# Three score banks, one turn bank, and router logits with tokens on the partitions

### Which function is being tuned?

```python
def ref(x, ctx, Wr, br, W1, W2, Ws1, Ws2):
    x = x + attention(layernorm(x), ctx, ctx)      # softmax(q k / sqrt(8)) v, 4 query heads to a key head
    xf = layernorm(x).reshape(-1, 256)
    s = sigmoid(xf @ Wr.T + br)                    # 32 experts in 8 groups of 4
    sg = s.reshape(T, 8, 4)
    top_g = top_k(top_k(sg, 2)[0].sum(-1), 4)[1]   # 4 groups, by the sum of their two best
    idx = top_k(where(in_groups(top_g), sg, 0), 6)[1]
    w = take(s, idx); w = 2.5 * w / w.sum(-1)
    moe = sum over experts e of gate[e] * (square(relu(xf @ W1[e].T)) @ W2[e].T)
    return x + moe + square(relu(xf @ Ws1.T)) @ Ws2.T
```

### What does the change do?

Second-pass scores go through banks 2, 3 and 6 in turn. Turned queries and turned shifts share bank 4, and each turn waits until all earlier ones are copied out. From the third sequence on, the next queries are turned after score 4 and not after score 5, and ScalarE copies them between the weights 4 and 5. The router's matmuls take the tokens as the weights and the router's 64 columns (high and low part) as the moving operand, so that the logits stand with tokens on the partitions: 16 matmuls of 64 columns for a half take the place of 4 of 512 columns, a copy by ScalarE and 4 turns with a folding matrix. VectorE adds the two parts and the bias. It takes the first half's scores before the last sequence's denominators, and its group scores before the last splits of the turned tokens. The loop of ScalarE's attention, which ran once, is written out.

```diff
...
@@ -164,8 +163,9 @@
         att_out = ps[:, 5, :].rearrange("p (n w) -> p n w", w=VW)[:, :, 0:KVH * (HD + 1)] \
             .rearrange("p n (h e) -> p h n e", h=KVH)
         SCORE_BANKS = (0, 1, 7)
+        WEIGHT_BANKS = (2, 3, 6)
         EARLY_BANK = (4, 7, 6, 5)
-        XT_BANK = (0, 1, 2, 0)
+        XT_BANK = (0, 1, 2, 3)
         LOGIT_BANK = (0, 1)
 
 
...
@@ -326,6 +326,13 @@
 
         @block.tensor
         def _(pe):
+            turned = [0, 0]
+
+            def turn_bank_free():
+
+                wait_reuse(pe, t1_copied, turned[0])
+                wait_reuse(pe, t2_copied, turned[1])
+
             def queries(b, p, f):
 
                 if f == 0 and isinstance(b, int) and b < DIRECT:
@@ -333,13 +340,14 @@
                     pe.wait_ge(q_first_ready[p], b // 2 + 1)
                 elif f == 0:
                     pe.wait_ge(q_split_ready, b - DIRECT + 1)
-                wait_reuse(pe, t1_copied, FILLS * b + f)
+                turn_bank_free()
                 cols = qsplit[p][:, :, :, :].rearrange("p h t d -> p (h t d)")
                 for g in range(GROUP):
                     at = (GROUP * f + g) * QROWS
                     last = pe.matmul(ps[0:QROWS, 4, g * P:(g + 1) * P], cols[:, at:at + QROWS], ident_r[:, :],
                                      start=True, stop=True)
                 last.then_inc(t1_done, 1)
+                turned[0] += 1
 
             def scores(b, p, n):
 
@@ -358,20 +366,21 @@
             def turn_shift(b, half):
 
                 pe.wait_ge(shift_ready, KVH * b + half + 1)
-                wait_reuse(pe, t2_copied, KVH * b + half)
+                turn_bank_free()
                 for g in range(GROUP):
-                    last = pe.matmul(ps[0:SROWS, 6, g * P:(g + 1) * P],
+                    last = pe.matmul(ps[0:SROWS, 4, g * P:(g + 1) * P],
                                      shift_split[:, half, g, :, :].rearrange("p r k -> p (r k)"), ident_r[:, :],
                                      start=True, stop=True)
                 last.then_inc(t2_done, 1)
+                turned[1] += 1
 
             def shifted_scores(b, p, n):
 
                 half, k = divmod(n, KV4)
                 if k == 0:
                     pe.wait_ge(t2_copied, KVH * b + half + 1)
-                wait_reuse(pe, probs_ready, KV * b + n - 1)
-                pe.matmul(ps[:, 2 + n % 2, :], k_pad[p][0:KROWS, half, k, :],
+                wait_reuse(pe, probs_ready, KV * b + n + 1 - len(WEIGHT_BANKS))
+                pe.matmul(ps[:, WEIGHT_BANKS[(KV * b + n) % len(WEIGHT_BANKS)], :], k_pad[p][0:KROWS, half, k, :],
                           qT[p][0:KROWS, half, :, :].rearrange("p g q -> p (g q)"), start=True, stop=True).then_inc(st_done, 1)
 
             def values(b, p, half):
@@ -411,7 +420,7 @@
                         turn_shift(b - 1, 1)
                     if late and n == 3:
                         turn_values(b - 2)
-                    if more and n == (KV - 3 if b >= EVEN else KV - 2):
+                    if more and n == (KV4 if b >= EVEN else KV - 2):
                         queries(b + 1, 1 - p, 0)
                     if n == (KV - 2 if more else KV - 3):
                         turn_shift(b, 0)
@@ -449,22 +458,16 @@
 
             def router(h):
 
-                toks = slice(h * HALF, (h + 1) * HALF)
                 pe.wait_ge(xT_ready, 2 * (h + 1))
-                k = 0
-                for c in range(C):
-                    for xt in (xT_hi, xT_lo):
-                        last = pe.matmul(ps[0:2 * EXPERTS, LOGIT_BANK[h], :], wr_parts[:, c, :, :].rearrange("p s e -> p (s e)"),
-                                         xt[:, c, toks], start=k == 0, stop=k == 2 * C - 1)
-                        k += 1
-                last.then_inc(logitT_done, 1)
-
-            def turn_logits(h):
-
-                pe.wait_ge(logitT_ready, h + 1)
-                for b in range(B // 2 * h, B // 2 * (h + 1)):
-                    last = pe.matmul(ps[:, 3, b * EXPERTS:(b + 1) * EXPERTS], logitT[:, b * P:(b + 1) * P], fold[:, :],
-                                     start=True, stop=True)
+                for m in range(B // 2):
+                    b = B // 2 * h + m
+                    k = 0
+                    for c in range(C):
+                        for xt in (xT_hi, xT_lo):
+                            last = pe.matmul(ps[:, LOGIT_BANK[h], m * 2 * EXPERTS:(m + 1) * 2 * EXPERTS],
+                                             xt[:, c, b * P:(b + 1) * P], wr_parts[:, c, :, :].rearrange("p s e -> p (s e)"),
+                                             start=k == 0, stop=k == 2 * C - 1)
+                            k += 1
                 last.then_inc(logit_done, 1)
 
             def layer1(i, j, h, between=None):
@@ -558,14 +561,13 @@
             values(last_b, 1, 1)
             layer1(0, -2, 0, between=lambda: turn_values(last_b))
             pe.wait_ge(fold_loaded, 16)
-            turn_logits(0)
             layer1(0, -1, 0)
             turn_tokens(2)
             turn_tokens(3)
             pe.wait_ge(t2_copied, KVH * B)
             layer1(0, 0, 0)
             router(1)
-            layer1(0, -2, 1, between=lambda: turn_logits(1))
+            layer1(0, -2, 1)
             pe.wait_ge(att_ready, B)
             layer1(0, 1, 0)
             for j in range(1 - SHARED, AHEAD - SHARED):
...
@@ -650,7 +652,7 @@
                     if n % KV4 == 0:
                         wait_reuse(eng, pv_done, KVH * b - 1 + n // KV4)
                     eng.wait_ge(st_done, KV * b + n + 1)
-                    eng.activation(probs[:, n, :], ps[:, 2 + n % 2, :], ACT.Exp, scale=SOFTMAX_SCALE).then_inc(probs_ready, 1)
+                    eng.activation(probs[:, n, :], ps[:, WEIGHT_BANKS[(KV * b + n) % len(WEIGHT_BANKS)], :], ACT.Exp, scale=SOFTMAX_SCALE).then_inc(probs_ready, 1)
 
             def values_of(b):
 
@@ -686,10 +688,13 @@
                     direct_hi(b + 1, 1 - p, 2)
                 if guess:
                     guess_of(3, 1, slice(0, B // 2))
-                weights_of(b - 1, range(4, 6))
+                weights_of(b - 1, range(4, 5))
+                if more and not early:
+                    copy_queries(b + 1, 1 - p, 0)
+                weights_of(b - 1, range(5, 6))
                 if middle is not None:
                     q_hi_of(middle)
-                if more:
+                if more and early:
                     copy_queries(b + 1, 1 - p, 0)
                 weights_of(b - 1, range(6, 7))
                 if rounded is not None:
...
@@ -819,19 +823,13 @@
                 bs = slice(B // 2 * h, B // 2 * (h + 1))
                 eng.wait_ge(logit_ready, h + 1)
                 eng.activation(expz[:, bs, :], logit[:, bs, :], ACT.Exp, scale=-1.0).then_inc(expz_ready, 1)
-
-            def logitT_of(h):
-
-                eng.wait_ge(logitT_done, h + 1)
-                eng.activation(logitT[:, h * HALF:(h + 1) * HALF], ps[0:2 * EXPERTS, LOGIT_BANK[h], :], ACT.Copy) \
-                   .then_inc(logitT_ready, 1)
 
             weights_of(B - 1, range(0, 2))
             values_of(B - 2)
             weights_of(B - 1, range(2, 3))
             copy_shift(B - 1, 1)
             weights_of(B - 1, range(3, KV))
-            logitT_of(0)
+            expz_of(0)
             values_of(B - 1)
             w1_hi_of(0, 0)
             w1_hi_of(0, 1)
@@ -841,9 +839,7 @@
             relu_half_of(1, 0)
             xT_hi_of(2)
             xT_hi_of(3)
-            expz_of(0)
             relu_half_of(2, 0)
-            logitT_of(1)
             expz_of(1)
             relu_half_of(0, 1)
             relu_half_of(3, 0)
...
@@ -1143,31 +1139,24 @@
                 dve.tensor_copy(xT_hi[:, :, 2 * n * P:2 * (n + 1) * P].rearrange("p c (m t) -> p m c t", m=2),
                                 ps[:, XT_BANK[n], :].rearrange("p (m c t) -> p m c t", m=2, c=C)).then_inc(xT_hi_ready, 1)
 
-            tokens(0, B // 2, 1)
-            denominators(B - 2)
-            divide(B - 2)
-            for n in range(2):
-                xT_hi_of(n)
-                xT_lo_of(n)
-            statistics(B - 2)
-            denominators(B - 1)
-            divide(B - 1)
-            residual(B - 1)
-            statistics(B - 1)
-            normalise(B // 2, B, 2)
-            xT_lo_of(2)
-            xT_lo_of(3)
-
-            def group_scores(h):
+            def scores(h):
 
                 bs = slice(B // 2 * h, B // 2 * (h + 1))
                 gs = slice(B // 2 * ROUTE_GROUPS * h, B // 2 * ROUTE_GROUPS * (h + 1))
+                parts = ps[:, LOGIT_BANK[h], 0:B * EXPERTS].rearrange("p (b s e) -> p b s e", b=B // 2, s=2)
                 dve.wait_ge(logit_done, h + 1)
-                dve.tensor_tensor(logit[:, bs, :], ps[:, 3, 0:B * EXPERTS].rearrange("p (b e) -> p b e", b=B)[:, bs, :],
-                                  br[:, :].unsqueeze(1).to_broadcast([P, B // 2, EXPERTS]), ALU.add).then_inc(logit_ready, 1)
```

(78 more changed lines are left out.)

### What did one profiled run look like?

One profiled execution on the slowest core, in us unless ns is written; L12 is line 12 of the kernel. 1 busy time (PEld: TensorE's weight loads), 2 busy tenths in 40 slices (PEclk: granted clock), 3 DMA queues, 4 the chain that ended last, 5 costly groups with the idle time before them and its releaser, 6 DMA issues.

```text
span 288.7 us, 4460 instructions
## 1 busy us (share of the span) xinstructions
PE 278.6 (96%) x1348; PEld 206.0 (71%) x1348; DVE 188.2 (65%) x323; ACT 193.0 (67%) x311; POOL 119.5 (41%) x183
## 2 busy tenths in 40 slices
PE   8889899999997999999999999999999999999996
PEld 6554455655545777788888888888888888888885
DVE  3699998888858694665456456446545645648953
ACT  4799788877853455595765766666576576669820
POOL 2767688653261182462333323323233332332610
PEclk9999999999999899999999999999999999999999
DMA  5920000000021003655443443534544444590103
GB/s 167 241 82 3 1 1 2 0 0 2 0 76 37 0 18 73 232 202 182 135 145 132 159 132 124 179 119 136 164 127 145 145 146 135 171 327 24 54 2 145
DMA packets 16576, 30.08 MB, mean 104 GB/s; under 512 B 2384, under 2 KB 11472, under 8 KB 16432
## 3 DMA queue, kind: packets, MB, share of 16 engines
q1 hardware_dynamic: 16416, 29.69, 31.9%
q10 hardware_dynamic: 144, 0.20, 0.2%
HBM read 28.70 MB, written 1.18 MB: 103 GB/s over the span
## 4 chain that ended last, share of the span: by engine, by line
PE 80%; DVE 13%; ACT 2%; issue 2%; SPq 1%; DMA 1%; ACTq 0%; DVEq 0%
PE ps L485 29%; PE ps L517 28%; PE ps L385 4%; PE ps L374 4%; PE ps L354 4%; DVE shift L981 4%; PE ps L526 3%; PE ps L340 1%; PE ps L535 1%; PE ps L394 1%; PE ps L457 1%; PE ps L363 1%; DVE ln_rstd L931 1%; DMA consts<-consts_in 1%; DVE xn L943 1%
## 5 line engine op out<-in xcount | busy, mean ns | idle before, releaser
L1229 DVE TENSOR_TENSOR act<-probs,gate_bc 128x1024 f32<-128x1024 f32 x27 | 33.7, 1247 | 65.9 <-ACT probs L730 65.9
L1347 POOL TENSOR_TENSOR w_lo<-w_raw,w_hi 128x256 fp32r<-128x256 f32 x32 | 31.4, 982 | 58.1 <-ACT w_hi L708 58.1
L1353 POOL TENSOR_TENSOR w_lo<-w_raw,w_hi 128x256 fp32r<-128x256 f32 x34 | 30.9, 911 | 51.7 <-ACT w_hi L717 48.8
L485 PE MATMUL ps<-xT_hi,w_hi 128*128 128x512 f32 x128 | 51.2, 400 | 0.0
L485 PE MATMUL ps<-xT_lo,w_hi 128*128 128x512 f32 x128 | 50.6, 396 | 0.0
L485 PE MATMUL ps<-xT_hi,w_lo 128*128 128x512 f32 x128 | 50.6, 395 | 0.0
L1238 DVE TENSOR_TENSOR act_lo<-act,act_hi 128x1024 fp32r<-128x1024 f32 x28 | 48.2, 1723 | 0.0
L517 PE MATMUL ps<-act_hi,w_hi 128*128 128x512 f32 x120 | 47.1, 393 | 0.2 <-DVE act_lo L1238 0.2
L517 PE MATMUL ps<-act_lo,w_hi 128*128 128x512 f32 x120 | 47.0, 392 | 0.0
L981 DVE TENSOR_REDUCE shift<-ps 128x4 f32<-128x512 f32 x64 | 42.7, 681 | 6.6 <-PE ps L354 6.2
L517 PE MATMUL ps<-act_hi,w_lo 128*128 128x512 f32 x120 | 46.7, 389 | 0.0
(11 more groups left out here) (169 smaller groups left out, 412.1 us busy)
## 6 DMA issues: line engine op xcount, KB each, us to landing
gate_bc<-gate_scratch SPq DMA_DIRECT2D x28, 512.0 KB, 3.6
w_raw<-w_in SPq DMA_DIRECT2D x68, 128.0 KB, 2.1
v_all<-v_in SPq DMA_DIRECT2D x1, 1024.0 KB, 9.9
krep<-gate_scratch SPq DMA_DIRECT2D x2, 512.0 KB, 4.5
k_parts<-gate_scratch SPq DMA_DIRECT2D x2, 512.0 KB, 9.2
x_all<-x_in SPq DMA_DIRECT2D x1, 768.0 KB, 5.5
out<-x_all SPq DMA_DIRECT2D x3, 256.0 KB, 2.1
krep<-krep_in SPq DMA_DIRECT2D x4, 144.0 KB
```

The source lines that it names most:

```text
L485: last = pe.matmul(ps[:, bank, :], w[:, c, :], xt[:, c, toks], start=k == 0, stop=k == 3 * C - 1)
L1229: dve.tensor_tensor(act[p][:, :], hid[:, slot, :], gates, ALU.mult).then_inc(act_done, 1)
L1347: pool.tensor_tensor(lo[:, :, :], w1_raw[j % 2][:, :, :], hi[:, :, :].bitcast(F32), ALU.subtract) \
L1353: pool.tensor_tensor(lo[:, :, :], w2_raw[j % 2][:, :, :], hi[:, :, :].bitcast(F32), ALU.subtract) \
```

### What were the times without the change?

| | before |
|---|---|
| median of 3 runs | 289.93 us |
| lowest and highest | 289.17, 291.39 us |
| the profiled execution's own time | 290.53 us |
| its span | 288.7 us |
| TensorE matmul busy | 278.6 us (96%) |
| VectorE busy | 188.2 us (65%) |
| ScalarE busy | 193.0 us (67%) |
| GpSimd busy | 119.5 us (41%) |
| TensorE in the chain that ended last | 80% |

### What did the forecast say?

The prediction took TensorE to bound the kernel nearly everywhere; 1.5 + 0.6 - 0.3 - 0.8 - 0.3 = 0.7 us gained gave 289.2 us, expected between 287.0 and 291.6 us.

### What happened to the run time?

The edit cost 1.0% of the run time.

The changed kernel took 294.04 us, the median of 22 runs (292.12 to 297.98), against 290.85 us, the median of 22 runs of the kernel before (289.17 to 293.43). The ratio is 1.0104 with a 95% interval of 1.008 to 1.0128: the kernel is about 3 us slower. Four of the 22 runs of the changed kernel, 296.7 to 298.0 us, count as slow runs and are left out of the ratio. The profiled execution took 294.56 us, its span is 292.8 us.

The account below looks back on a forecast made before the run.

Parts of the forecast that it names:

- its gain of 0.7 us: Whole kernel: 1.5 + 0.6 - 0.3 - 0.8 - 0.3 us, giving 289.2 us.
- the one bank for all turns: Attention: sharing should fit between copies in full steps; 0.3 us lost in the first two, where VectorE is busy throughout.
- its sentence on the other side: Low clock through more of the router and first-step turn-bank stalls: 2.5 us lost, 292.4 us; slower by over 1%: 0.15.
- the third score bank: Five full attention steps: removes the second wait and some of the first, about 0.3 us a step, 1.5 us gained.
- The idle times of 0.18 and 0.33 us: One attention step: second-pass scores wait 0.18 us for the turned shift's copy, 0.33 us for exponentials that free a bank.
- 0.6 us more in the last attention step: Last attention step, where ScalarE waits 0.82 us for a score matmul: third score bank gains about 0.6 us more.
- put the last token turns off by 0.8 us: Router's first half: 16 matmuls take about 1.9 us; 0.8 us moves ahead of the last value products, lengthening the path.
- cost 0.3 us more in its second half: Router's second half, at a lower clock: 16 small matmuls and VectorE's earlier group scores cost about 0.3 us more.
- earlier logits of the first half: Kernel's end: earlier logits gain nothing, since TensorE has expert work until the gates come.

Follow-up runs that it names:

- attention part alone: Against the kernel before: one turn bank, three score banks, queries moved, router as before; 292.00 us (10 runs), ratio 1.0067.
- router alone: Against the kernel before: attention kept, the change's router, scores and their order taken in; 292.70 us (8 runs), ratio 1.0075.

### Why was the prediction wrong?

The forecast was 289.2 us, no change, and at most 291.6 us; measured were 294.04 us against 290.85 us, 1.0% slower. The forecast stood on 289.93 us, the median of 3 runs, which the 22 runs put 0.9 us higher; with its gain of 0.7 us it would still have been some 4 us short.

**Main cause, and the step that failed: the forecast let the one bank for all turns fit between the copies, and put only 0.3 us against it in the first two steps.** With queries and shifts in one bank, TensorE stands until the other's copy has left it. In the full steps the copies come nearly in time. In the first three attention steps they don't. Shifts are turned there directly behind queries or one pair of scores behind them, and in two of the three cases ScalarE had two exponentials ahead of the copy; VectorE has the first normalisation's work besides its maxima and copies a shift late. TensorE waited there 0.77, 1.14 and 0.82 us for ScalarE's copies and 0.39 and 1.27 us for VectorE's. None of these waits for a bank is in the trace before, which has smaller ones in their places, so that 1.7 us remained on balance. The attention part alone took 1.9 us more than the kernel before (ratio 1.0067), the shared bank alone with the old order of turns 4.0 us more (1.0137), and an own bank for the shifts of the first three sequences took the whole change from 1.0104 to 1.0016, about 2.5 us of the 3. The forecast had looked at the copies in a full step and only guessed at the start of the kernel. It had the cause in its sentence on the other side, as one of two stalls worth 2.5 us together; the loss was 3 us.

**The forecast gave the third score bank 0.3 us a full step, 1.5 us in all: this gain isn't there.** The full step takes 8.12 us after (value products from 53.40 to 61.52 us), and 8.1 before. The idle times of 0.18 and 0.33 us that the forecast added up stand ahead of weight loads, which run beside the matmuls. The chain of waits of one full step before shows what they are worth:

```profile
54.90 0.44 PE ps L394 x4
55.34 0.24 PE ps L354
55.57 0.36 PE ps L374
...
56.17 0.39 PE ps L374
56.56 0.32 PE ps L340 x4
56.87 0.28 PE ps L354
57.16 0.24 PE ps L374
57.40 0.24 PE ps L363 x4
```

A second-pass score (L374) with no wait adds 0.24 us, the one that waits for its bank 0.39: the wait of 0.33 us costs 0.15. The same step after:

```profile
58.80 0.44 PE ps L403 x4
59.24 0.24 PE ps L362
59.48 0.36 PE ps L383
59.84 0.32 PE ps L347 x4
60.16 0.28 PE ps L362
60.44 0.24 PE ps L383
60.68 0.24 PE ps L362
60.92 0.24 PE ps L383
61.16 0.36 PE ps L371 x4
```

The 0.39 is gone, and the shift turn, which now waits for the copied queries, adds 0.36 instead of 0.24. So 0.15 us were won and 0.12 given back. The first of the two waits, for the copy of the shift, is on ScalarE's order and stayed at 0.36.

**The forecast gave the third bank 0.6 us more in the last attention step: half right, and half given back.** From the first value products of the sixth sequence to those of the seventh the traces show 8.5 us before and 8.2 after, and from there to those of the eighth 6.3 and 5.9. Together that is 0.7 us, in the part of the kernel where no turn of a shift waits for a copy of queries any more. About 0.3 us of it is lost again at once: the router now waits 0.45 us for VectorE's split of the turned tokens. The router starts 3.5 us later than before, where the full steps stood 3.9 us behind. In the run times nothing of it can be seen: the kernel with an own shift bank early, three score banks later and the old router took 290.17 us (0.9991, 0.9961 to 1.0021).

**The forecast let the new router put the last token turns off by 0.8 us, and cost 0.3 us more in its second half: the first held, the second didn't show.** 16 matmuls took 1.95 us for 1.9 forecast, and with the router alone the last token turns stood 0.81 us later. From these turns to the gates the trace of the change takes 18.4 us (95.11 to 113.52) and the one before 18.8 (90.86 to 109.65), so that the second half cost nothing there. The time with the router alone, though, rose by 2.2 us (1.0075, 1.004 to 1.011). Of that, 0.9 us are left between runs at the same mean clock of 0.994 (two runs against eight), near the 0.8 forecast; the rest goes with the lower clock of its other runs. On top of the changed attention the router added 1.1 us (1.0104 less 1.0067), and on top of the attention with its own bank 0.7 us, with overlapping intervals. So its share in the change wasn't pinned down; the three measurements are 0.7, 1.1 and 2.2 us. The layout isn't what costs: the same matmuls behind the last value products, with VectorE and ScalarE in the old order, gave 0.9991. The Trainium skill, TensorE: Matmul & The Clock Gate, section "LDWEIGHTS (loading the stationary operand)", has the load time go by the number of columns; by its formula 128 columns take 107 ns, an estimate. The trace agrees: the 16 matmuls, each with 128 columns of weights and only 64 moving columns, follow each other every 0.11 us.

**What the sum left out: the clock.** In the trace after, TensorE had little to do from 35 to 37.2 us and then worked at 0.50 of full speed from 38.5 to 41.5 us; eight value matmuls added 1.86 us to the chain instead of 1.00. The stretches of both kernels (busy times of TensorE, its weight loads, VectorE, ScalarE, GpSimd, then granted clock, DMA share and GB/s) stand before:

```profile
35.00:45.00 10.00, 9.73 (x63) 5.31 (x63) 9.23 (x19) 9.26 (x18) 8.46 (x17) 1.00 0.01 2
```

and after:

```profile
35.00:45.00 10.00, 8.53 (x42) 4.72 (x43) 8.20 (x17) 7.59 (x16) 5.97 (x13) 0.83 0.00 1
```

With the attention part alone the same 1.27 us wait for VectorE's copy ended at 36.3 us, and the clock was 0.50 from 38.5 to 41.5 us too. The traces of the other six kernels, without this wait, have 1.00 there. That ties this one stretch to the wait in two traces out of two. As a rule it doesn't hold: the shared bank alone has the most stalls, eight, and a mean clock of 0.993 or 0.994 in all four runs, while the kernel with its own shift bank early has none of them and a clock of 0.971 in its trace.

In the first series the runs of the kernel before had a mean granted clock of 0.982 to 1.000. The changed kernel's own 22 runs had 0.971 to 0.994, in none a full one. Runs with the same clock give the loss without that: at 0.994 the 8 of before averaged 290.9 us and the 5 of the change 292.5, at 0.988 it was 291.7 (3) against 294.1 (10). So about 2 us of the 3 are there at the same clock, and the rest goes with a lower clock. Whether the waits bring that lower clock was not tested by a kernel of its own, and stays open. The Trainium skill, TensorE: Matmul & The Clock Gate, section "HAM oscillation — how this bites in real kernels", tells of a kernel whose matmuls start at the low clock after each long wait for data. The trace agrees at one place: after the wait of 3.00 us ahead of the last token turns the clock was 0.74 from 95 to 98 us and 0.53 from 98 to 100 us. The kernel before has the same there after its 1.87 us (0.61 from 92 to 94.5 us), so that it is no loss of the change's own.

**What was right:** that TensorE bounds these stages, that earlier logits of the first half gain nothing at the end (the gates came 3.9 us later after the change, as everything else), and that the router's first half, put ahead of the last value products, puts off the chain that ends in the last token turns.

### What carries over to other kernels?

When two uses are to share a bank, look at the longest time from write to copy in every phase, above all at the start, where the copying engines have other work, and at what stands between the two writes in the program's order; the steady step says nothing on it. Idle time ahead of a weight load is not what its wait costs: take the difference of what the chain adds for the same matmul with and without the wait. A block of work put ahead of the instruction on which a long chain hangs puts that chain off by the length that it adds (0.8 us here), even when it saves as much somewhere else; moved behind it, it was free here. And two traces can differ by a stretch of low clock that the change has nothing to do with: compare runs of the same clock before a difference is put down to the change.

### What did the runs show of the hardware?

The granted clock fell in some executions of the same kernel and not in others. From 11.5 to 14.5 us both kernels run the same part of the program; in the trace before the clock was 1.00 there, in the trace after 0.50, and a first-pass score took 0.63 us instead of 0.40. In the first series the kernel before had runs at 1.000 with 289.3 to 290.4 us and at 0.988 with 291.6 to 292.0 us, so that a step of 0.012 in the mean clock went with some 2 us of 290. The mean clock alone doesn't give the time: five runs with the router alone had 0.977, and four of them took 292.6 to 292.9 us, the fifth 295.4 us. What made the difference between these runs isn't known, as only the fastest run of this kernel has a trace.

A wait ahead of a weight load cost the chain less than its length: 0.33 us of waiting made the second-pass score add 0.39 us instead of 0.24.
